# Narrow products eight packs ahead of the wide ones, and another order of work in the last set of a Gram-triangle kernel

## What was changed

On TensorE the narrow products of a set run eight packs ahead of the wide ones (`LEAD`): eight narrow packs first, then wide pack n with narrow pack n + 8, and eight wide packs last. The waits stand at the packs where they are now needed, and the wait for all flips, which VectorE held before its first wide copy, is now TensorE's. In the last set ScalarE copies the fourth wide bank, VectorE turns the rows before the corner, and ScalarE issues the corner's store.

```diff
@@ -175,9 +180,6 @@
                     store_set(s - 1)
             sp.wait_ge(squares_done, (SETS - 1) * SQUARES + SQUARES // 2)
             store(SETS - 1, 0, row_start[HALF // 2])
-            sp.wait_ge(corner_packed, SETS)
-            sp.wait_ge(long_packed, 1)
-            store(SETS - 1, row_start[HALF], TRI)
             sp.wait_ge(squares_done, SETS * SQUARES)
             store(SETS - 1, row_start[HALF // 2], row_start[HALF])
             for i in range(2):
@@ -213,21 +215,29 @@
             def rows_of(e):
                 return x_flipped[:, e].rearrange("d q (b f) -> d q b f", f=F)
 
-            def products(e, packs):
-
-                for p in packs:
-                    for q in range(QUADS):
-                        rows = rows_of(e)[:, q, p, :]
-                        m = pe.matmul(wide_ps[q * HALF:(q + 1) * HALF, p * F:p * F + WIDE],
-                                      rows[:, HALF:], rows[:, :WIDE], start=True, stop=True)
-                    if p % PART == PART - 1:
-                        m.then_inc(wide_in_psum, 1)
-                    for q in range(QUADS):
-                        rows = rows_of(e)[:, q, p, :]
-                        m = pe.matmul(narrow_ps[q * HALF:(q + 1) * HALF, e, p * HALF:p * HALF + NARROW],
-                                      rows[:, :HALF], rows[:, :NARROW], start=True, stop=True)
-                if packs.stop == LOT:
+            def wide(n):
+
+                e, p = n // LOT, n % LOT
+                for q in range(QUADS):
+                    rows = rows_of(e)[:, q, p, :]
+                    m = pe.matmul(wide_ps[q * HALF:(q + 1) * HALF, p * F:p * F + WIDE],
+                                  rows[:, HALF:], rows[:, :WIDE], start=True, stop=True)
+                if p % PART == PART - 1:
+                    m.then_inc(wide_in_psum, 1)
+
+            def narrow(n):
+                e, p = n // LOT, n % LOT
+                for q in range(QUADS):
+                    rows = rows_of(e)[:, q, p, :]
+                    m = pe.matmul(narrow_ps[q * HALF:(q + 1) * HALF, e, p * HALF:p * HALF + NARROW],
+                                  rows[:, :HALF], rows[:, :NARROW], start=True, stop=True)
+                if p == LOT - 1:
                     m.then_inc(narrow_in_psum, 1)
+
+            def in_turn(packs):
+                for n in packs:
+                    wide(n)
+                    narrow(n + LEAD)
 
             def first_half_ready(s):
 
@@ -237,7 +247,10 @@
                 pe.wait_ge(wide_moved, s * (HALVES * WIDE_BANKS) + 1)
 
             def second_half_ready(s):
-
+                pe.wait_ge(flip_by_act, (s + 1) * ACT_BANKS)
+                pe.wait_ge(flip_by_dve, (s + 1) * DVE_BANKS)
+
+            def first_bank_free(s):
                 pe.wait_ge(wide_moved, s * (HALVES * WIDE_BANKS) + 2)
 
             def second_bank_free(s):
@@ -245,6 +258,7 @@
                 pe.wait_ge(wide_moved, s * (HALVES * WIDE_BANKS) + 3)
 
 
+            LEAD = PART
 
 
 
@@ -256,11 +270,16 @@
                 flip_lots(s, range(1, LOTS - 1))
                 first_half_ready(s)
                 flip_lots(s, range(LOTS - 1, LOTS))
-                products(0, range(0, LOT))
+                for n in range(LEAD):
+                    narrow(n)
+                in_turn(range(0, LEAD))
                 second_half_ready(s)
-                products(1, range(0, PART))
+                in_turn(range(LEAD, LOT))
+                first_bank_free(s)
+                in_turn(range(LOT, HALF - LEAD))
                 second_bank_free(s)
-                products(1, range(PART, LOT))
+                for n in range(HALF - LEAD, HALF):
+                    wide(n)
                 for n in range(BANKS):
                     flip(s + 1, n)
 
@@ -287,12 +306,19 @@
                 narrow_out(s, parity, 1)
 
             over_sets(act, body)
+            act.wait_ge(wide_in_psum, SETS * (HALVES * WIDE_BANKS))
+            act.activation(*wide_of(1, 1, 1), ACT.Copy).then_inc(last_moved, 1)
             act.wait_ge(corner_turned, SETS)
             act.wait_ge(stored[1], 16 * (SETS // 2 - 1))
             for c in range(HALF, LONG):
                 m = act.activation(*packed(1, c), ACT.Copy)
             m.then_inc(long_packed, 1)
 
+            act.wait_ge(long_packed, 1)
+            act.wait_ge(corner_packed, SETS)
+            act.dma_start(out_sets[SETS - 1][:, row_start[HALF]:],
+                          triangles[1][:, PAD + row_start[HALF]:]).then_inc(stored[1], 16)
+
         @block.vector
         def _(dve):
             def flip_out(s, n):
@@ -304,8 +330,6 @@
                     if not (isinstance(s, int) and s < 2):
 
                         dve.wait_ge(squares_done, (s - 1) * SQUARES)
-
-                    dve.wait_ge(flip_by_act, (s + 1) * ACT_BANKS)
                 if e == 0 and i == 1:
 
                     dve.wait_ge(x_loaded[0], (s + 2) * 16)
@@ -327,7 +351,9 @@
             def corner_out(s, parity, part):
                 cols = columns[parity][:, NARROW + HALF:, :]
                 if part == 0:
-                    dve.wait_ge(wide_moved, (s + 1) * (HALVES * WIDE_BANKS) + 1)
+                    dve.wait_ge(wide_moved, (s + 1) * (HALVES * WIDE_BANKS) + (0 if last(s) else 1))
+                    if last(s):
+                        dve.wait_ge(last_moved, 1)
                     if not (isinstance(s, int) and s < 2):
 
                         dve.wait_ge(corner_packed, s - 1)
@@ -383,14 +409,16 @@
                     squares(s - 1, 1 - parity, range(12, 16))
                 wide_out(s, parity, 0, 1)
                 wide_out(s, parity, 1, 0)
-                wide_out(s, parity, 1, 1)
+                if not last(s):
+                    wide_out(s, parity, 1, 1)
 
             dve.memset(triangles[0][:, :PAD], 0.0).then_inc(wide_moved, 1)
             dve.memset(triangles[1][:, :PAD], 0.0).then_inc(narrow_moved, 1)
             over_sets(dve, body)
+
+            rows_out(SETS - 1, 1, range(16))
             corner_out(SETS - 1, 1, 0)
             corner_out(SETS - 1, 1, 1)
-            rows_out(SETS - 1, 1, range(16))
             squares(SETS - 1, 1, range(16))
```

More of the change, by code:

```diff
@@ L74, in build_gram_triangle @@
         narrow_moved = sem("narrow_moved")
+        last_moved = sem("last_moved")
         corner_turned = sem("corner_turned")
@@ L93, in first, with last @@
             return isinstance(s, int) and s == 0
+        def last(s):
+            return isinstance(s, int) and s == SETS - 1
         BEYOND = 1
```

## What the kernel has to compute

```python
gram = jnp.einsum('bfd,bgd->bfg', x, x)      # x: (2048, 64, 128)
iu, ju = jnp.triu_indices(64, k=1)
return gram[:, iu, ju]
```

## The kernel as it stood

| what | value |
|---|---|
| time, median of 3 runs | 234.27 us (233.93 to 234.37) |
| the profiled execution's own time | 234.61 us |
| its span | 232.8 us |
| TensorE matmul / weight load busy | 212.5 us (91%) / 207.4 us (89%) |
| VectorE / ScalarE / GpSimd busy | 174.4 / 122.6 / 67.0 us |
| mean granted TensorE clock | 0.976 |
| one steady set, from first product to first product | 12.7 us |
| TensorE's idle time before wide products, put down to issue | 6.6 us in all, 4.3 us the longest, in the first set |
| first of the last set's three stores issued | 228.37 us |
| the three stores (444, 248 and 316 KB), DMA busy from about 229.2 to 231.9 us | 2.7 us |

### Its profile

How to read it: one execution, slowest core, us unless ns; L and a number is a source line. 1 busy time by engine, 2 the same in 40 slices (tenths; PEclk the granted TensorE clock), 3 DMA queues, 4 the chain that set the end, 5 groups by cost and what they waited for, 6 DMA issues and landing times.

```text
span 232.8 us, 20757 instructions
## 1 busy us (share of the span) xinstructions
PE 212.5 (91%) x9224; PEld 207.4 (89%) x9224; DVE 174.4 (75%) x674; ACT 122.6 (53%) x242; POOL 67.0 (29%) x485
## 2 busy tenths in 40 slices
PE   2992699999999999999999999999999999999950
PEld 2972699999999999999999999999999999999940
DVE  0221269697979889796979798897969797988974
ACT  2550165573819284655739193746557391937440
POOL 1000007060432507070614325070706133150720
PEclk9997699999999999999999999999999999999996
DMA  6999039999999999999999999999999999998044
GB/s 232 397 413 392 15 115 335 425 368 371 420 414 421 408 420 407 415 404 420 389 401 405 415 408 409 415 411 406 404 413 398 413 410 411 403 402 337 6 177 177
DMA packets 21180, 83.83 MB, mean 360 GB/s; under 512 B 2352, under 2 KB 2608, under 8 KB 21168
## 3 DMA queue, kind: packets, MB, share of 16 engines
q1 hardware_dynamic: 21168, 83.70, 90.8%
HBM read 67.17 MB, written 16.52 MB: 359 GB/s over the span
## 4 chain that ended last, share of the span: by engine, by line
PE 89%; issue 3%; DMA 3%; DVE 2%; ACT 1%; SPq 0%; DVEq 0%
PE flip_ps L203 49%; PE wide_ps L221 27%; PE narrow_ps L227 14%; DMA x_rows<-x_dram 3%; DVE triangles L325 2%; ACT x_flipped L271 1%; SPq L151 0%; DVE columns L313 0%; DVE corner L336 0%; DVEq L44 0%; DVE triangles L349 0%; DVE corner L334 0%
## 5 line engine op out<-in xcount | busy, mean ns | idle before, releaser
L203 PE MATMUL flip_ps<-ident,x_rows 128*128 128x128 f32 x1032 | 119.8, 277 | 5.1 <-DMA x_rows<-x_dram 4.5
L203 PEld LDWEIGHTS flip_ps<-ident,x_rows 128*128 128x128 f32 x1032 | 114.7, 142 | 6.8 <-issue 4.7
L140 POOL COPY triangles<-corner 128x7 f32<-128x7 f32 (+30 forms) x479 | 66.3, 198 | 159.4 <-DVE corner L336 159.4
L271 ACT ACTIVATE x_flipped<-flip_ps 128x512 f32<-128x512 f32 x192 | 101.4, 599 | 14.8 <-PE flip_ps L203 14.7
L221 PE MATMUL wide_ps<-x_flipped 128*32 128x63 f32 x4096 | 93.9, 223 | 6.6 <-issue 6.6
L221 PEld LDWEIGHTS wide_ps<-x_flipped 128*32 128x32 f32 x4096 | 88.5, 114 | 9.8 <-issue 9.8
L227 PE MATMUL narrow_ps<-x_flipped 128*32 128x31 f32 x4096 | 92.5, 195 | 0.0
L227 PEld LDWEIGHTS narrow_ps<-x_flipped 128*32 128x32 f32 x4096 | 91.2, 112 | 0.0
L325 DVE STREAM_TRANSPOSE triangles<-columns 128x64 f32<-128x64 f32 x496 | 73.8, 209 | 2.2
L313 DVE COPY columns<-wide_ps 128x504 f32<-128x504 f32 x64 | 43.7, 683 | 34.8 <-PE wide_ps L221 33.3
L280 ACT ACTIVATE columns<-narrow_ps 128x496 f32<-128x496 f32 x32 | 18.7, 586 | 87.7 <-PE narrow_ps L227 87.7
(11 more groups left out here) (3 smaller groups left out, 0.3 us busy)
## 6 DMA issues: line engine op xcount, KB each, us to landing
x_rows<-x_dram SPq DMA_DIRECT2D x128, 512.0 KB, 7.7
out_dram<-triangles SPq DMA_DIRECT2D x15, 1008.0 KB, 8.9
out_dram<-triangles SPq DMA_DIRECT2D x1, 444.0 KB, 2.5
out_dram<-triangles SPq DMA_DIRECT2D x1, 316.0 KB, 3.0
out_dram<-triangles SPq DMA_DIRECT2D x1, 248.0 KB, 2.7
x_rows<-x_dram SPq DMA_DIRECT2D x1, 64.0 KB, 5.7
```

The lines of the kernel that those rows point to most:

```text
L140: m = pool.tensor_copy(*packed(parity, c))
L203: t = pe.transpose(flip_ps[:, at:at + P], x_rows[:, n // BANKS, j, :], ident[:, :])
L271: act.activation(*flips_of(n), ACT.Copy).then_inc(flip_by_act, 1)
```

## Expected

TensorE was taken to bound the kernel, with only the last set's tail hanging on VectorE and the stores. Steady sets counted nothing and the tail 0.8 us: 234.27 - 0.8 = 233.45, predicted as 233.5 us, between 232.8 and 236.0.

## On the chip

New time over old: 1.0047, so close to no change.

The changed kernel takes 235.64 us (median of 22 runs; 234.57 to 237.23), the kernel before 234.43 us (median of 22 runs in the same comparison). The ratio is 1.0047, with a 95% interval of 1.0029 to 1.0065: it is slower, by 0.7 to 1.5 us. The profiled execution of the changed kernel took 235.99 us.

The account below looks back on a forecast made before the run.

Parts of the forecast that it names:

- the side to which 0.30 was given: Whole kernel: the outcome slower than before, chance 0.30, against 0.56 for faster by over 0.2% and 0.14 for within 0.2%.
- the change removes no product and no wait that TensorE feels in the steady sets: TensorE's steady sets: eight narrow packs only move to the front and eight wide to the end; counted as nothing.
- if these two shares stay what they are: Steady sets: a pack's 0.17 us, wide four 0.11 and narrow four 0.06, assumed unchanged when the kinds no longer alternate.
- The strongest way to the other side: Steady sets: narrow products alone go at 0.085 us a four, adding 0.2 us to each of 16 sets, 3.2 in all.
- The tail: Last set: first store starts 0.8 us earlier; VectorE's squares end 0.9 us earlier, at about 228.45 instead of 229.36 us.

## Review

### Why the prediction was wrong

The forecast was 233.5 us, faster, in a range of 232.8 to 236.0; measured were 235.64 us, slower by 0.47% (0.29 to 0.65%). The measured time lies in the range, but on the side to which 0.30 was given, and for a reason that in the larger part was not thought of.

The step that failed was the sentence that the change removes no product and no wait that TensorE feels in the steady sets, so that nothing was counted for them. It asked whether a wait would be met, and not what a met wait costs to execute. The main cause of the measured outcome is that a steady set's product block grew from 5.691 to 5.802 us, 16 x 0.111 = 1.77 us in all, on the engine that bounds the kernel. It has two parts:

- The two waits for all flips, new in the middle of TensorE's product stream, cost 0.063 us a set, 1.0 us in all. Merging them into one wait whose threshold the loop already holds brought the block to 5.739 us and the kernel to 234.57 us, no different from before (ratio 0.998 to 1.004). The two waits alone, put into the kernel before, made it 1.3 us slower (235.82 against 234.53 us) and its blocks 0.088 to 0.104 us longer; so the two parts of the growth do not simply add, and 0.025 us a set could be booked on either. Each wait needed a sequencer instruction, two in a row, 0.10 us apart. One such instruction left the block at 5.740 us, and two semaphore instructions without register arithmetic made it 5.827 us. So two in a row cost and one does not; whether by their number or by their time together was not tested.
- The order itself costs 0.048 us a set, 0.77 us in all. The step of the prediction that fails here is "if these two shares stay what they are": eight narrow packs alone take 0.549 us where 0.50 is their share in the mixed stream, and eight wide packs alone, 0.110 us each instead of 0.113, give back only 0.03. To the start of the block's last product that nets 0.025 us, and 0.013 with a lead of four packs instead of eight. The other 0.023 us is there with either lead: the first flip starts 0.149 us after a block that ends on a wide product and 0.126 us after one that ends on a narrow one. The mechanism of both stays open.

The strongest way to the other side was named as narrow products that lose their pace, at 0.085 us instead of 0.060 for a narrow group and 3.2 us in all, which gives 236.7 us, outside the range that the prediction itself stated. The direction was right and it is a part of the cause: alone, narrow groups took 0.069 us. But the order's whole price was a quarter of that, 0.77 us, and the larger part, the waits, was not among the ways named. That the outcome came near the upper end of the range is owed to two costs and a gain of other sizes, not to this reckoning.

The tail was forecast rightly, in mechanism and nearly in size. The first of the last stores was to start 0.8 us earlier and the squares to end 0.9 us earlier; relative to the end of the last product block both come 1.04 us earlier, and the span ends 1.03 us earlier (8.6 against 9.7 us). VectorE begins to turn the rows 0.2 us before the last wide product ends, and ScalarE copies the last wide bank beside it. With the lead but the old tail the kernel was 1.95 us slower than the one before (236.48 against 234.53 us), where the changed one is 1.21 us slower; with the new tail but no lead VectorE waited 1.41 us for the narrow bank, and no gain could be measured (234.12 against 234.53 us, ratio 0.995 to 1.001). By the traces the lead costs 1.8 us in sixteen sets for 1.0 us in one tail, and the tail gains that only with the lead.

1.77 less 1.03 is 0.74 us; measured were 0.7 to 1.5 us. Whether the first set takes part in the rest is open: over the ten profiled kernels, the first product of the second set came between 37.0 and 39.3 us, a wider spread than the remainder.

### What to carry to other kernels

In a stream of short instructions on the engine that bounds the kernel, a wait that is always met can still cost: count the sequencer instructions that it adds in one place, and multiply what they cost by the trips of the loop. Here two in a row cost 0.063 to 0.104 us a trip and one cost nothing, so it was enough to let one semaphore stand for both conditions, with steps such that its threshold is a value the loop already holds, or one register instruction away. A rearrangement that pays only in the last trip should be done only in the last trip (this was not tried here), or be shown to cost the others nothing; starts of neighbouring records show this where busy shares do not.

### What the runs showed of the hardware

- TensorE's sequencer took one instruction between two products without a gap (block 5.740 us against 5.739), and with a second one, 0.10 to 0.11 us behind the first, the next group came 0.07 to 0.10 us late. The first instruction starts when the loads of the group before it begin, about 0.1 us before the next group's would: that is all the lead that it has here. The Trainium skill, page "TensorE: Matmul & The Clock Gate" (its table of specifications), gives TensorE a queue depth of 64 with weight loads pulled ahead of matmuls in flight. This case's traces show loads ahead of their matmuls by 0.03 us (wide) to 0.05 us (narrow), a few instructions, and a stream of products that runs dry over two sequencer instructions, 0.2 us together.
- Matmuls of products of 32 columns, four products side by side and two matmuls to each, start 7.5 ns apart on the mean where narrow and 14.2 ns where wide in the mixed stream (groups of 0.060 and 0.113 us for 8). Narrow ones alone start 8.6 ns apart (0.549 us for 64), wide ones alone 13.8 (0.110 us for 8). So alone the narrow ones are slower by some 10% (0.549 us where 0.50 was their share) and the wide ones faster by 3%.
- The granted clock was 1.00 in the steady sets of both kernels, so the growth of the block is not the clock; both have one stretch of 6.8 us at half clock in the first set (20.3 to 27.2 us before, 23.1 to 29.9 us after), and fall to half again only after the last product.
